# Second block of a transformer kernel: routing, scatters and the second state-space part in another order, with matmuls whose products nobody reads

### What is the reference?

```python
def _layernorm(x, axis=-1, eps=1e-05): ...
# x is (4, 512, 128)
x = x + attn_a(_layernorm(x), ...)
x = x + ffn(_layernorm(x), W1, W2, Wr)      # first mixture of experts
x = x + attn_b(_layernorm(x), ...)          # state-space layer with its own dense part
x = x + ffn(_layernorm(x), W1, W2, Wr)      # second mixture of experts

def attn_b(x, ...):
    ...                                     # gates, concept, spectral convolution y
    y_proj = spectral_out @ Wfs.T * output_scale
    x2 = residual + (y_proj * gate_values + concept_preserved) / 2.0
    xn2 = _ln(x2, norm2_g, norm2_b)
    h = gelu(xn2 @ W1.T + b1)
    return x2 + h @ W2.T + b2

def ffn(x, W1, W2, Wr):                     # 8 experts, the best 2 of each token
    probs = softmax(einsum('btd,ed->bte', x, Wr))
    topk_vals, topk_idx = top_k(probs, 2)
    gate = topk_vals / topk_vals.sum(-1) at topk_idx
    h = silu(einsum('btd,efd->btef', x, W1))
    return einsum('bte,btef->btd' with W2, gate, h)
```

### What was edited?

On VectorE the router's moments leave `add` and follow later; `choose(0)` is in one piece, ahead of `normalize` of group 3; each group's slots come before the next group's `add`, down to `slots(2)` before `add(3)`. On GpSimd `add_input` waits for x2 instead of the normalized rows, and comes ahead of the router's root of group 0; the root of group g+1 comes after the first two scatters of group g instead of before all eight; the scatters of group 3 go in two runs of four between three results, instead of two after each of four results; the exponentials of the gaps come later. On TensorE the calls of the second part stand in another order, and 2, 3, 3 and 2 matmuls of 512 columns are added whose products are not read: ahead of `spectral_out(0)`, ahead of `transposed2(0)`, between `logits(2)` and `ranks(2)`, and ahead of `transposes(3)`.

```diff
@@ VectorE @@
                 dve.wait_ge(s_x, b + 1)
-                router.moments(dve, b)
...
             add(0)
+            router.moments(dve, 0)
             ln.normalize(dve, xh2, xi, 2)
             router.normalize(dve, 0)
             second_x(3)
-            router.read_logits(dve, 0)
-            router.first_choice(dve, 0)
-            ln.normalize(dve, xh2, xi, 3)
-            router.second_choice(dve, 0)
+            router.choose(dve, 0)
             add(1)
             router.slots(dve, 0)
+            router.moments(dve, 1)
+            ln.normalize(dve, xh2, xi, 3)
             router.normalize(dve, 1)
-            add(2)
             router.choose(dve, 1)
             router.slots(dve, 1)
-            add(3)
+            add(2)
+            router.moments(dve, 2)
             router.normalize(dve, 2)
             router.plan(dve, 0)
             router.choose(dve, 2)
             router.slots(dve, 2)
+            add(3)
+            router.moments(dve, 3)
             router.normalize(dve, 3)
             expert(0)
@@ GpSimd @@
-                pool.wait_ge(ln.s_done, TPB * (b + 1))
+                pool.wait_ge(s_x2, b + 1)
...
             ln.inverse_root(pool, minus_half, 2)
+            add_input(2)
             router.inverse_root(pool, 0)
-            add_input(2)
...
-            router.inverse_root(pool, 1)
-            router.scatter(pool, 0, 0)
-            router.scatter(pool, 0, 1)
-            router.inverse_root(pool, 2)
-            router.scatter(pool, 1, 0)
-            router.scatter(pool, 1, 1)
-            router.inverse_root(pool, 3)
-            router.scatter(pool, 2, 0)
-            router.scatter(pool, 2, 1)
+            def scatter_and_root(g):
+                router.scatter(pool, g, 0, range(0, 2))
+                router.inverse_root(pool, g + 1)
+                router.scatter(pool, g, 0, range(2, 4))
+                router.scatter(pool, g, 1)
+
+            for g in range(3):
+                scatter_and_root(g)
             pool.drain()
-            for i in range(4):
-                expert(4 + i)
-                router.scatter(pool, 3, i // 2, range(2 * (i % 2), 2 * (i % 2) + 2))
-            for i in range(8, 12):
+            expert(4)
+            router.scatter(pool, 3, 0)
+            expert(5)
+            router.scatter(pool, 3, 1)
+            for i in range(6, UNROLLED):
                 expert(i)
             router.gap_exponentials(pool)
@@ TensorE @@
-            for b in range(2):
-                spectral_out(b)
+            def unread(bank, n):
+                for _ in range(n):
+                    pe.matmul(ps[:, bank, :].rearrange("p (k n) -> p k n", n=P), c["ident"][:, :], bc(c["ident"][:, :], TPB, 1),
+                              start=True, stop=True)
...
+            pe.wait_ge(s_zc, 2)
+            unread(4, 2)
+            for b in range(2):
+                spectral_out(b)
+            unread(4, 3)
             first, second = range(0, 2), range(2, 4)
             transposed2(0)
             hidden(0)
             spectral_out(2)
+            transposed2(1)
             out(0)
-            transposed2(1)
             hidden(1)
             spectral_out(3)
             pe.wait_ge(s_x2, 3)
             router.transposes(pe, 0)
             transposed2(2)
-            out(1, first)
+            out(1, range(0, 1))
             pe.wait_ge(s_x2, B)
             router.logits(pe, 0)
-            out(1, second)
-            hidden(2)
+            out(1, range(1, 4))
+            hidden(2, first)
+            router.ranks(pe, 0)
+            hidden(2, second)
+            out(2, first)
             transposed2(3)
-            router.ranks(pe, 0)
-            out(2)
             router.transposes(pe, 1)
-            hidden(3, first)
+            out(2, second)
             router.logits(pe, 1)
-            hidden(3, second)
-            out(3, first)
+            hidden(3)
             router.ranks(pe, 1)
-            out(3, second)
+            out(3)
             pe.wait_ge(s_tc2, B)
             router.totals(pe, 0)
             router.transposes(pe, 2)
             router.logits(pe, 2)
+            unread(7, 3)
             router.ranks(pe, 2)
             router.totals(pe, 1)
+            unread(7, 2)
             router.transposes(pe, 3)
             pe.wait_ge(s_x, B)
             expert(0)
```

More of the change, by code:

```diff
@@ L2113, in expert @@
                 experts.results(pool, i, i % 4)
-            router.inverse_root(pool, 1)
-            router.scatter(pool, 0, 0)
-            router.scatter(pool, 0, 1)
-            router.inverse_root(pool, 2)
-            router.scatter(pool, 1, 0)
-            router.scatter(pool, 1, 1)
-            router.inverse_root(pool, 3)
-            router.scatter(pool, 2, 0)
-            router.scatter(pool, 2, 1)
-            pool.drain()
-            for i in range(4):
-                expert(4 + i)
-                router.scatter(pool, 3, i // 2, range(2 * (i % 2), 2 * (i % 2) + 2))
-            for i in range(8, 12):
+            def scatter_and_root(g):
[5 more added lines that the diff above has]
+                scatter_and_root(g)
+            pool.drain()
+            expert(4)
[3 more added lines that the diff above has]
+            for i in range(6, UNROLLED):
                 expert(i)
             router.gap_exponentials(pool)
-            over_slot_tiles(pool, lambda i, u: experts.results(pool, i, u), NSLOT + 4, begin=12)
+            over_slot_tiles(pool, lambda i, u: experts.results(pool, i, u), NSLOT + 4, begin=UNROLLED)
         @block.scalar
```

### Where does the old version spend its time?

One profiled execution on the slowest core, in us unless ns is written; L12 is line 12 of the kernel. 1 busy time (PEld: TensorE's weight loads), 2 busy tenths in 40 slices (PEclk: granted clock), 3 DMA queues, 4 the chain that ended last, 5 costly groups with the idle time before them and its releaser, 6 DMA issues. The chain is left out here.

```text
span 574.9 us, 12247 instructions
## 1 busy us (share of the span) xinstructions
PE 485.4 (84%) x3527; PEld 347.7 (60%) x3528; DVE 397.4 (69%) x1310; ACT 238.7 (42%) x486; POOL 319.4 (56%) x368
## 2 busy tenths in 40 slices
PE   1998899999999996888999189899689838999990
PEld 1444545554554633888999134557557627989990
DVE  3787988888788876674446746965788776545464
ACT  1224477667766782433445033210034303334440
POOL 1356176965237567557565587228233674786452
PEclk9999999999999998899999679999889965999995
DMA  7067313115231201445346100000000112332254
GB/s 205 14 173 226 104 44 105 60 51 149 86 111 52 96 13 54 118 127 132 100 107 185 47 1 1 0 1 1 0 0 2 33 41 67 96 96 84 74 161 119
DMA packets 46521, 45.08 MB, mean 78 GB/s; under 512 B 13141, under 2 KB 39952, under 8 KB 46320
## 3 DMA queue, kind: packets, MB, share of 16 engines
q1 hardware_dynamic: 35872, 28.60, 18.4%
q0 software_dynamic: 4544, 9.35, 4.8%
q10 hardware_dynamic: 6048, 6.43, 3.9%
HBM read 30.64 MB, written 15.12 MB: 80 GB/s over the span
## 5 line engine op out<-in xcount | busy, mean ns | idle before, releaser
L1256 ACT ACTIVATE store<-ps 128x512 f32<-128x512 f32 x160 | 90.3, 596 | 40.7 <-PE ps L816 40.4
L1029 DVE TENSOR_REDUCE at_mx<-ps 128x1 f32<-128x512 f32 (+1 forms) x128 | 72.9, 616 | 13.9 <-PE ps L803 13.5
L474 POOL DMA_INDIRECT expert_rows<-r_rows,r_sloti x64 | 62.7, 979 | 18.9 <-issue 17.8
L801 PE MATMUL ps<-at_hats 72*128 72x512 bf16 (+3 forms) x256 | 67.7, 302 | 5.3 <-DVE at_mx L1029 3.5
L1343 POOL TENSOR_SCALAR_AFFINE_SELECT store<-store 128x512 f32<-128x512 f32 x64 | 38.8, 633 | 45.1 <-ACT store L1256 45.0
L816 PE MATMUL ps<-at_hats 74*128 74x512 bf16 (+3 forms) x256 | 60.3, 299 | 1.4 <-ACT store L1256 1.1
L610 POOL DMA_INDIRECT expert_results<-at_vall x39 | 39.1, 1004 | 31.3 <-DVE at_vall L552 24.1
L610 POOL DMA_INDIRECT expert_results<-store x39 | 39.5, 1013 | 28.6 <-DVE store L552 17.3
L833 PE MATMUL ps<-store,at_vext 128*32 128x128 f32 (+3 forms) x512 | 48.7, 456 | 1.3 <-ACT at_oT_more L1221 1.3
L803 PE MATMUL ps<-c_mask_q_bf,c_ident_bf 128*128 128x128 bf16 x256 | 49.8, 220 | 0.0
L584 PE MATMUL ps<-store 128*128 128x128 f32 x312 | 44.1, 287 | 1.7 <-issue 0.9
(11 more groups left out here) (322 smaller groups left out, 1035.2 us busy)
## 6 DMA issues: line engine op xcount, KB each, us to landing
at_hats<-parts SPq DMA_DIRECT2D x48, 96.0 KB
at_hats<-parts SPq DMA_DIRECT2D x16, 288.0 KB
moe_w<-moe_w_dram SPq DMA_DIRECT2D x8, 512.0 KB, 4.3
at_vall<-expert_rows SPq DMA_DIRECT2D x39, 64.5 KB
store<-expert_rows SPq DMA_DIRECT2D x39, 64.5 KB
at_hats<-expert_results SPq DMA_DIRECT2D x8, 256.0 KB, 4.5
sm_gates<-expert_results SPq DMA_DIRECT2D x8, 256.0 KB, 3.4
store<-ssm_tables_dram SPq DMA_DIRECT2D x35, 57.0 KB
```

Source lines behind the costliest of these rows:

```text
L474: pool.indirect_dma_start(self.xs_dram[:, :], bass.IndirectOffsetOnAxis(self.sloti[:, n, k:k + 1], 0), self.rows[:, k, n, :], None).then_i ...
L801: pe.matmul(bankA(n)[:, col:col + (t + 1) * P], hatq[0:MROW, slot, h, t * P:(t + 1) * P], hatk[0:MROW, slot, h, 0:(t + 1) * P], start=True ...
L1029: m = dve.tensor_reduce(mx[:, u % 2, t, h:h + 1], bankA(n)[:, 0:(t + 1) * P], AX.X, ALU.max)
L1256: act.activation(pt[:, u % 2, j // 2, S * (j % 2):S * (j % 2 + 1)], bankB(n), ACT.Exp).then_inc(s_e, 1)
```

### How fast was the old version?

| | |
|---|---|
| time, median of 3 runs | 580.76 us (579.52 to 582.94) |
| profiled execution | 576.62 us, span 574.9 us |
| TensorE busy | 485.4 us, 84% of the span |
| VectorE busy | 397.4 us, 69% |
| GpSimd busy | 319.4 us, 56% |
| ScalarE busy | 238.7 us, 42% |
| mean granted TensorE clock | 0.942 of full speed |

### Faster or slower?

Run time went up by 0.98%.

The changed kernel takes 585.36 us (median of 20 runs), the kernel before 580.93 us (20 runs in all). The ratio is 1.0098, 95% interval 1.0075 to 1.0122: about 5.7 us slower. The two medians lie only 4.4 us apart, since the ratio leaves slow runs out and they do not. The forecast was 577.6 us.

What follows compares the result with a forecast made beforehand. No engine was taken as full; a chain through TensorE, VectorE, ScalarE and GpSimd ends in scatters, then TensorE's experts run nearly without a gap. Gains of 2 + 3 - 2, about 3 us, gave 577.6 us, range 572.5 to 581.8.

Steps and rivals of the forecast that it cites:

- the unread products save 1.6 us at `spectral_out(0)`: TensorE's wait ahead of `spectral_out(0)`: unread products fill it, where the clock averaged 0.76 afterwards; estimated gain about 1.6 us.
- they save 1.6 us at `hidden(0)`: TensorE's `hidden(0)`: unread products fill the wait; it took 5.26 us against 3.70 us for `hidden(1)`; gain about 1.6 us.
- the scatters start 5 us sooner: GpSimd's scatters: the new order of `choose(0)` and `slots(0)` starts them some 5 us sooner, beyond the clock's gain.
- much of this is given back: Groups 1 and 2: slots not ready, roots behind two scatters (2.5 us); first expert about 2 us earlier, not 7 or 8.
- group 3's transposes come 5 us after `slots(2)`: TensorE's transposes of group 3, on which the first expert waits, come only some 5 us after `slots(2)`.
- the three products fit into the wait for the ranks of group 2: After `logits(2)`, 2.8 us at full clock fits the 3.99 us wait; at 0.50, 5.6 us delays `ranks(2)` by 1.6 us.
- the products may give the first experts up to 3 us through the clock: First experts on TensorE: the three products after `logits(2)` may bring the clock back sooner, worth up to 3 us.
- scatters of group 3 in fours cost 2 us: GpSimd's scatters of group 3 in fours delay the second and third tile's results, holding later copies; cost about 2 us.
- 2 + 3 - 2 = 3 us of gain: Whole kernel: first expert 2 us earlier, plus 3 us from the clock, minus 2 us for scatters in fours.
- The way named for the other side: Clock stays at half, products delay `ranks(2)`, group 3 and first expert, scatters cost 2 us: 583 us; slower outcome's chance 0.15.

### Why was the prediction wrong?

The change made the kernel slower by a ratio of 1.0098, about 5.7 us, because of two orders, and both are shown. Positions "behind the mark" are counted from a VectorE instruction just ahead of all changed work, which starts at 404.63 us before and at 407.82 us after. First, the router's inverse root of group 3 stands behind the slots of group 2 on both engines (its moments on VectorE, two scatters on GpSimd). It starts 3.8 us later behind the mark (70.33 us, before 66.52 us), and with it come group 3's transposes, which TensorE must run before the first expert: that expert comes 2.3 us later. Second, scattering group 3 in fours instead of pairs between results costs 2.9 us: from GpSimd's first write of an expert result to TensorE's last expert product on the chain it took 64.85 us before and 67.77 us after, and 64.78 us with the pairs put back. With both orders put back and all else of the change kept, the kernel took 577.08 us, ratio 0.9943 to the kernel before; with the moments and roots alone put back 581.33 us (1.0001); with the scatters alone in pairs 584.50 us (1.0059).

Point by point:

- That the unread products save 1.6 us at `spectral_out(0)`: right. In a kernel without the products the next VectorE step starts 7.68 us behind the mark, with them 6.14 us, and the clock is 1.00 from 410 to 415 us where it was 0.76.
- That they save 1.6 us at `hidden(0)`: wrong, it takes 5.40 us, and 5.26 us before. After the products TensorE idled 1.93 us, ran 0.66 us of transposes and idled 0.87 us, and the granted clock is 0.72 over 420 to 425 us, half speed (1.2 GHz) for part of it. The Trainium skill, TensorE: Matmul & The Clock Gate, section "What's actually happening", says that the clock is throttled by default and that activity releases the throttle; the trace agrees in kind: a few products in a wait did not keep the clock up through what followed. No saving is shown here at all: `hidden(0)` took 5.26 and 6.43 us in two kernels without the products, and 5.40 us in five and 6.39 us in one with them.
- That the scatters start 5 us sooner, beyond the clock's gain of 3 us: mis-sized. They start 39.70 us behind the mark, before 45.01 us: 5.3 us sooner in all.
- That much of this is given back, since the slots of groups 1 and 2 will not be ready, and the first expert still comes 2 us earlier: right in kind and too small, and this is the step that failed. I let the slots of group 2 keep part of the lead; for an expert 2 us earlier they would have had to come some 4.5 us earlier (an estimate: the first expert at 69.7 us, less the 6.4 us that it took from those slots to it). They keep none: their last instruction starts 67.64 us behind the mark, before 67.82 us. The lead is 4.9 us at the slots of group 0, 1.8 us at those of group 1 and 0.2 us at those of group 2, and GpSimd waits 2.37 and 3.19 us for slots.
- That group 3's transposes come 5 us after `slots(2)`: right, 5.5 us, where it was 1.3 us before. With no lead left at `slots(2)`, that puts the first expert 2.3 us later, not 2 us earlier.
- That the three products fit into the wait for the ranks of group 2: right, 2.82 us at full clock, and the engine still idled 2.12 us. It hung on the clock: with the roots left as in the change and only the moments of groups 2 and 3 early again, the same products took 5.47 us at the low clock and held the ranks back by 1.2 us.
- That the products may give the first experts up to 3 us through the clock, which went into the sum in full: the second step that failed. After the 2.54 us of idle time ahead of group 3's transposes the clock was at 0.50 from 480 to 485 us, and first expert to first result took 12.4 us, not less than the 12.0 us before. Where the first expert did start at full clock (transpose of 0.27 instead of 0.45 us, with the moments and roots early), the clock was down again some five microseconds later (eight products took 2.05 us, where full clock takes 1.06 us), and the stretch took 12.1 us. What a clock that stays full there would be worth, no run shows.
- That scatters of group 3 in fours cost 2 us: right in kind, measured 2.9 us. The third result now goes out 13.1 us after the first (507.36 and 494.27 us), where it was 7.9 us, and TensorE waits 3.66 us; the next products then run at a lower clock, 1.69 us instead of 1.15 us. That lower clock is what the forecast left out: in a kernel with the same scatters and nearly the same wait (3.49 us), where the clock stayed full, the cost was 1.5 us.

So 2 + 3 - 2 = 3 us of gain should have read -2.3 - 0.4 - 2.9 = -5.6 us. Of the 8.6 us between them 4.3 are the first expert, 3.4 the clock of the experts and 0.9 the scatters. The way named for the other side, that the products delay the ranks at half clock, was not the way it went.

What stays open: why the slots of group 2 have no lead. Putting the two orders back does not bring it back (68.21 us behind the mark), so something ahead of them holds them too, and no run took that apart. And with both orders put back the profiled execution from the mark to the last product is only 0.84 us shorter than before, while the timed ratio says 3.3 us (1.2 to 5.4). Each kernel has one profiled execution, and the one of the kernel before, 576.62 us, was shorter than every one of its 20 timed runs (578.77 us and more).

### What carries over to other kernels?

When several engines run fixed orders, starting a queue sooner is worth nothing unless its last member comes sooner: follow the last group, not the first, through every engine's order, and ask what must run in order ahead of the next stage. A short step that feeds the next group (here an inverse root of 1.3 us) belongs ahead of long work that waits for something late, on all engines that touch it; moved on one engine alone it stays held by the other. A filler in a wait is free only while the wait is longer than the filler at the low clock: here the same three products took 2.82 us in one kernel and 5.47 us in another. And on an engine that both scatters and returns buffers, the returns should stay evenly spread, since the consumer stops at the longest gap.

### What did the hardware show that was not expected?

GpSimd's `add_input` slows the VectorE work beside it, and its new place moved that onto a step that TensorE waits for. Four normalizations of 128x128 took 1.11 us in the kernel before and 1.98 us in the changed one, where GpSimd's addition (1.26 us) ran beside them; this is VectorE in order of time, after:

```profile
418.39 1.98 DVE L1496 TENSOR_SCALAR sm_arena<-sm_xi,sm_ln_mv,sm_ln_rstd 128x128 f32<-128x128 f32 x4 [0.99 <-POOL sm_ln_rstd L1491]
```

and GpSimd at that time:

```profile
418.26 1.26 POOL L2102 TENSOR_TENSOR x<-x,sm_xi 128x512 f32<-128x512 f32 x1
```

In the kernel before, the same addition slowed another VectorE step, which takes 0.69 us elsewhere; first GpSimd, then VectorE:

```profile
417.92 1.27 POOL L2101 TENSOR_TENSOR x<-x,sm_xi 128x512 f32<-128x512 f32 x1 [1.30 <-DVE sm_arena L1496]
```
```profile
418.54 1.21 DVE L1903 TENSOR_TENSOR sm_xi<-sm_xi,sm_arena 128x512 f32<-128x512 f32 x1
```

VectorE's busy time is the same in both kernels (397.4 and 397.1 us), which fits a loss that only moved. In the changed kernel the longest of the sixteen normalizations took 1294 ns, their median is 340 ns. TensorE waits for it ahead of `transposed2(0)`, and it eats 0.9 us of the 1.5 us that the unread products had won there. The Trainium skill, SBUF — State Buffer, section "Who interferes with whom", says that a `tensor_scalar` can enter a mode in which it takes the pair of ports shared with GpSimd, and that the one issued first blocks the other for its whole instruction; the trace agrees, with one instruction of 1294 ns beside an addition of 1.26 us. No run here moved the addition back alone, so its share of the total wasn't measured by itself.
